# Scores, head products and u products moved to other places in the loop of a graph layer kernel

**Profiler page.** One profiled execution on the slowest core, in us unless ns is written; L12 is line 12 of the kernel. 1 busy time (PEld: TensorE's weight loads), 2 busy tenths in 40 slices (PEclk: granted clock), 3 DMA queues, 4 the chain that ended last, 5 costly groups with the idle time before them and its releaser, 6 DMA issues.

```text
span 415.8 us, 5443 instructions
## 1 busy us (share of the span) xinstructions
PE 385.1 (93%) x1964; PEld 330.4 (79%) x1964; DVE 256.3 (62%) x727; ACT 144.9 (35%) x313; POOL 121.6 (29%) x159
## 2 busy tenths in 40 slices
PE   4999999999999999899999999999999999988840
PEld 3778899898888998878889989778998888756730
DVE  6878855454674443884674348837744487566863
ACT  3321421521234243222336433223455234054162
POOL 3501030210024400243548000746380002283045
PEclk9999999999999999999999999999999999999985
DMA  8100000300002300603434004344240040106024
GB/s 221 39 2 0 2 0 0 104 0 2 0 25 77 102 2 0 204 0 76 86 105 124 26 19 123 104 99 92 88 129 27 0 123 16 39 9 95 1 76 127
DMA packets 26943, 24.54 MB, mean 59 GB/s; under 512 B 2978, under 2 KB 20260, under 8 KB 26916
## 3 DMA queue, kind: packets, MB, share of 16 engines
q1 hardware_dynamic: 23348, 17.90, 14.0%
q0 software_dynamic: 2752, 6.29, 7.4%
q10 hardware_dynamic: 816, 0.00, 0.1%
HBM read 15.28 MB, written 8.91 MB: 58 GB/s over the span
## 4 chain that ended last, share of the span: by engine, by line
PE 75%; DVE 15%; ACT 4%; POOL 3%; issue 1%; DMA 1%; SPq 0%; DVEq 0%; POOLq 0%; ACTq 0%
PE left L769 21%; PE yps L701 18%; PE left L791 15%; PE att L701 6%; PE yps L734 5%; DVE tv L1244 3%; PE att L757 2%; POOL rstd L401 2%; ACT r L531 2%; PE att L798 1%; PE yps L1019 1%; DVE smg L1311 1%; DVE tv L1238 1%; DVE y L1219 1%; DMA r<-in_adj_dram 1%
## 5 line engine op out<-in xcount | busy, mean ns | idle before, releaser
L701 PE MATMUL yps<-rh,kth 128*128 128x384 f32 x192 | 65.1, 339 | 0.0
L701 PE MATMUL yps<-rh,ktl 128*128 128x384 f32 x192 | 64.3, 335 | 0.0
L701 PE MATMUL yps<-rl,kth 128*128 128x384 f32 x192 | 64.3, 335 | 0.0
L1202 DVE TENSOR_TENSOR ktl<-left,kth 128x512 fp32r<-128x512 f32 x32 | 22.0, 689 | 37.1 <-ACT kth L524 37.0
L1210 DVE TENSOR_TENSOR y2l<-yps,y2h 128x256 fp32r<-128x256 f32 x32 | 13.5, 422 | 50.8 <-ACT y L547 50.7
L387 POOL CAST xh<-xraw 128x512 fp32r<-128x512 f32 x15 | 10.3, 688 | 106.2 <-DMA xraw<-in_x_dram 88.4
L701 PEld LDWEIGHTS yps<-rh,kth 128*128 128x128 f32 x192 | 36.1, 188 | 0.6 <-issue 0.2
L701 PEld LDWEIGHTS yps<-rl,kth 128*128 128x128 f32 x192 | 36.1, 188 | 0.4
L546 ACT ACTIVATE y2h<-yps 128x256 fp32r<-128x256 f32 x32 | 12.3, 384 | 69.2 <-PE yps L701 69.0
L701 PEld LDWEIGHTS yps<-rh,ktl 128*128 128x128 f32 x192 | 36.0, 188 | 0.0
L524 ACT ACTIVATE kth<-left 128x512 fp32r<-128x512 f32 x32 | 19.0, 593 | 37.5 <-PE left L769 37.5
(11 more groups left out here) (297 smaller groups left out, 935.0 us busy)
## 6 DMA issues: line engine op xcount, KB each, us to landing
xraw<-in_x_dram SPq DMA_DIRECT2D x16, 256.0 KB, 4.1
x_rows<-y SPq DMA_DIRECT2D x12, 256.0 KB, 2.1
r<-x_rows SPq DMA_DIRECT2D x3, 1024.0 KB, 7.9
out_dram<-r SPq DMA_DIRECT2D x12, 256.0 KB, 2.3
u_rows_d<-tv SPq DMA_DIRECT2D x6, 256.0 KB, 2.1
r<-in_adj_dram SPq DMA_DIRECT2D x4, 256.0 KB, 4.0
out_dram<-xraw SPq DMA_DIRECT2D x4, 256.0 KB, 2.3
r<-u_rows_d,small POOLq DMA_INDIRECT x12, 5.6
```

Source lines behind the costliest of these rows:

```text
L701: mm = pe.matmul(out_ap, l, r, start=(i == 0), stop=(i == len(todo) - 1))
L1202: dve.tensor_tensor(ktl[:, b % 2, j, :], left[(j - 1) % 2][:, :], kth[:, b % 2, j, :].bitcast(F32), ALU.subtract).then_inc(left_free, 1)
```

**Starting point.**

| what | value |
|---|---|
| median of 3 runs | 419.89 us (419.4 to 422.24) |
| the profiled execution's own time | 417.55 us |
| span of its profile | 415.8 us |
| TensorE matmuls (PE) busy | 385.1 us, 93% |
| VectorE (DVE) busy | 256.3 us, 62% |
| ScalarE (ACT) busy | 144.9 us, 35% |
| GpSimd (POOL) busy | 121.6 us, 29% |
| mean granted clock of TensorE | 0.982 |

**Computes.**

```
h = x @ fc_in_w.T + fc_in_b                     # x is 16 x 512 x 128
repeat 8 times:                                 # Euler steps
    h = h + 1/8 * (alpha/2 * (adj @ h - h) + h @ w_eff - h + x)
x = layernorm(x + h)
q, v = x @ W_lin.T, x @ W_val.T                 # 4 heads of 32
e = a . leaky_relu(q[src] + q[dst]) + log(adj[src, dst] + 1e-8)   # 256 edges
attn = softmax of e over the edges of one src
y[src] += attn * v[dst]
out = layernorm(x + y @ W_out.T)
```

**Patch.** No operation is added or dropped. Within the loop body of chunks 1 to 3, on TensorE, ScalarE and VectorE alike: x's third turn moves ahead of the third batch's first left product; the ends of b = 3 are turned with those of b = 2; the second `lin` stands between the two left products of b = 3; `scores` and x's fourth turn stand ahead of the third y products; the head products stand between the halves of the last y products; u's tiles stand ahead of S's third tile. VectorE's softmax is cut in two, with a y split between, and its weighting and edge sums are spread among the last y splits.

```diff
@@ -618,6 +618,8 @@
                 y_copy(c, 0, 1)
                 if c >= 2:
                     normalise(1, c - 2, 0, r2)
+                if attend:
+                    xt_copy(c, 2)
                 baby_hi(c, 2, 1)
                 if c >= 2:
                     normalise(1, c - 2, 1, r2)
@@ -634,13 +636,13 @@
                 if c >= 2:
                     normalise(1, c - 2, 2, r2)
                 if attend:
-                    xt_copy(c, 2)
                     gather_hi(c - 1, 2, att[0][:, :], gh[:, 0, :])
+                    gather_hi(c - 1, 3, att[1][:, :], gh[:, 1, :])
                 else:
                     xt_copy(c, 3)
                 baby_hi(c, 3, 1)
                 if attend:
-                    gather_hi(c - 1, 3, att[1][:, :], gh[:, 1, :])
+                    lin(c - 1, 1, *att)
                 baby_hi(c, 3, 2)
                 if head:
 
@@ -648,11 +650,9 @@
                     act.activation(log_c, a_edge, ACT.Ln, bias=log_eps).then_inc(logs, 1)
                     act.activation(small[:, 94:95], ones[:, 0:1], ACT.Exp)
                 if attend:
-                    lin(c - 1, 1, *att)
-                y_copy(c, 2, 0)
-                if attend:
                     xt_copy(c, 3)
                     exponential(c - 1)
+                y_copy(c, 2, 0)
                 y_copy(c, 2, 1)
                 if c >= 2:
                     normalise(1, c - 2, 3, r2)
@@ -664,7 +664,7 @@
                 for t in range(NT):
                     act.wait_ge(left_free, LEFT_JOBS * c + S_JOB + t + 1)
                     act.activation(sh[:, t, :], y1[:, t, :], ACT.Copy).then_inc(s_hi, 1)
-                    if attend and t == 2:
+                    if attend and t == 1:
                         for i in range(ET):
                             u_copy(c - 1, i)
 
@@ -907,6 +907,9 @@
                     pe.wait_ge(pow_lo, 3 * NT)
                 rights(c, 0, 0)
                 rights(c, 0, 1)
+                if attend:
+                    pe.wait_ge(xt_free, CB * c + 2)
+                    turn_x(c, 2)
                 baby(c, 2, 1, p1h, p1l)
                 if head:
                     pe.wait_ge(rows_copied, 1)
@@ -914,7 +917,7 @@
                 baby(c, 2, 2, p2h, p2l)
                 if attend:
 
-                    pe.wait_ge(xt_free, CB * c + 2)
+                    pe.wait_ge(xt_free, CB * c + 3)
                     pe.wait_ge(ends_added, ET * c)
                     turn_ends(c - 1, 0)
                     turn_ends(c - 1, 1)
@@ -934,12 +937,11 @@
 
                     pe.wait_ge(v_copied, 2 * c - 1)
                     pe.wait_ge(q_leaky, 2 * c - 1)
-                    turn_x(c, 2)
                     turn_ends(c - 1, 2)
+                    turn_ends(c - 1, 3)
                 baby(c, 3, 1, p1h, p1l)
                 if attend:
-                    pe.wait_ge(xt_free, CB * c + 3)
-                    turn_ends(c - 1, 3)
+                    lin(c - 1, 1, gh, gl, att)
                 baby(c, 3, 2, p2h, p2l)
                 if head:
                     pe.wait_ge(xt_free, CB)
@@ -948,24 +950,22 @@
                         mm = pe.matmul(att[0][0:2 * BABY, t * P:(t + 1) * P], u012[:, t, :], ident[:, :], start=True, stop=True)
                     mm.then_inc(u012_turned, 1)
                 else:
-                    lin(c - 1, 1, gh, gl, att)
-                rights(c, 2, 0)
-                if attend:
                     scores(c - 1, att[0])
 
                     pe.wait_ge(v_copied, 2 * c)
                     turn_x(c, 3)
+                rights(c, 2, 0)
                 rights(c, 2, 1)
                 if head:
                     turn(1, BABY)
                 rights(c, 3, 0)
-                rights(c, 3, 1)
-                if head:
-                    u_step(2, p3h, p3l)
-                else:
+                if attend:
 
                     pe.wait_ge(xt_free, CB * (c + 1))
                     attention(c - 1, *att)
+                rights(c, 3, 1)
+                if head:
+                    u_step(2, p3h, p3l)
                 s_tile(c, 0)
                 s_tile(c, 1)
                 if head:
@@ -974,10 +974,10 @@
                     for i in range(ET):
                         mm = pe.matmul(att[0][:, i * P:(i + 1) * P], log_rep[:, i, :], ident[:, :], start=True, stop=True)
                     mm.then_inc(log_row_ready, 1)
-                s_tile(c, 2)
                 if attend:
                     u_tile(c - 1, 0)
                     u_tile(c - 1, 1)
+                s_tile(c, 2)
                 s_tile(c, 3)
                 if head:
 
@@ -1302,16 +1302,23 @@
                 sm(cc, 3, dve.tensor_tensor_scan(smg[:, ::-1], seg[:, E:0:-1], smf[:, ::-1], LOWEST, ALU.add, ALU.max))
                 dve.tensor_tensor(smg[:, :], sme[:, :], smg[:, :], ALU.subtract).then_inc(sm_step, 1)
 
-            def softmax_sum(cc):
+            def softmax_total(cc):
 
                 dve.wait_ge(sm_exp, cc + 1)
                 sm(cc, 5, dve.tensor_tensor_scan(smg[:, :], same[:, :], smf[:, :], 0.0, ALU.mult, ALU.add))
 
                 sm(cc, 6, dve.tensor_tensor_scan(sme[:, ::-1], seg[:, E:0:-1], smg[:, ::-1], LOWEST, ALU.add, ALU.max))
+
+            def softmax_weights(cc):
+
                 sm(cc, 7, dve.reciprocal(smg[:, :], sme[:, :]))
                 dve.tensor_tensor(attn_h[:, :], smf[:, :], smg[:, :], ALU.mult)
                 sm(cc, 8, dve.tensor_tensor(sme[:, :], smf[:, :], smg[:, :], ALU.mult))
                 dve.tensor_tensor(attn_l[:, :], sme[:, :], attn_h[:, :].bitcast(F32), ALU.subtract).then_inc(attn_ready, 1)
+
+            def softmax_sum(cc):
+                softmax_total(cc)
+                softmax_weights(cc)
 
             def body(c, attend):
                 head = not attend
@@ -1391,6 +1398,8 @@
                     edge_onehots()
                 else:
                     add_ends(c - 1)
+                if attend:
+                    xt_lo(c, 2)
                 baby_lo(c, 2, 1)
                 if head:
                     xt_lo(c, 2)
@@ -1413,21 +1422,22 @@
                     stage(ROW(1), BABY, u012[:, :, 0:BABY])
                     xt_lo(c, 3)
                 else:
-                    xt_lo(c, 2)
                     gather_lo(c - 1, 2, att[0][:, :], gh[:, 0, :], gl[:, 0, :])
+                    gather_lo(c - 1, 3, att[1][:, :], gh[:, 1, :], gl[:, 1, :])
                 baby_lo(c, 3, 1)
                 if attend:
-                    gather_lo(c - 1, 3, att[1][:, :], gh[:, 1, :], gl[:, 1, :])
+                    leaky(c - 1, 1, att[0])
                 baby_lo(c, 3, 2)
                 if head:
                     u_copy(1)
                     node_counts(range(PAIRS))
                 else:
-                    leaky(c - 1, 1, att[0])
+                    softmax_max(c - 1, att[0][:, 0:E])
+                    xt_lo(c, 3)
+                    softmax_total(c - 1)
                 y_split(c, 2, 0, attend)
                 if attend:
-                    xt_lo(c, 3)
-                    softmax_max(c - 1, att[0][:, 0:E])
+                    softmax_weights(c - 1)
                 y_split(c, 2, 1, attend)
                 if head:
                     dve.wait_ge(u_turned, 2)
@@ -1438,16 +1448,17 @@
                     ins.then_inc(log_rep_ready, 1)
                     node_counts(range(PAIRS, NT))
                     node_rows()
-                else:
-                    softmax_sum(c - 1)
+                if attend:
+                    attend_values(c - 1, 0, att[0][:, :], v_weighted)
                 y_split(c, 3, 0, attend)
+                if attend:
+                    attend_values(c - 1, 1, att[1][:, :], v_weighted)
+                    sum_edges(c - 1, 0)
                 y_split(c, 3, 1, attend)
                 if head:
                     u_copy(2)
                 else:
-                    for p in range(2):
-                        attend_values(c - 1, p, att[p][:, :], v_weighted)
-                        sum_edges(c - 1, p)
+                    sum_edges(c - 1, 1)
                 s_add(c, 0)
                 s_split(c, 0)
                 s_add(c, 1)
```

More of the change, by code:

```diff
@@ L961, in body @@
                 rights(c, 3, 0)
+                if attend:
+                    pe.wait_ge(xt_free, CB * (c + 1))
+                    attention(c - 1, *att)
                 rights(c, 3, 1)
@@ L964, in body @@
                     u_step(2, p3h, p3l)
-                else:
-                    pe.wait_ge(xt_free, CB * (c + 1))
-                    attention(c - 1, *att)
                 s_tile(c, 0)
```

**After the run.** The edit hardly moved the run time (+0.45%).

The changed kernel took 421.63 us (median of 20 runs, 420.29 to 423.88), the kernel before 419.92 us (20 runs, 418.5 to 423.06). The ratio is 1.0045, 95% interval 1.0027 to 1.0064: slower by 0.45%, about 1.9 us. The profiled execution took 421.37 us. Of the 24 executions of the kernel before that were measured beside the experiments one, 424.1 us at a mean clock of 0.970, was in a slower state of the chip and stands in no comparison.

The account below looks back on a forecast made before the run. TensorE was taken to bound the loop, so only its idle time could be won: -3.0 (softmax waits) + 0.5 (S's first tile) + 0.8 (lin) = -1.7 us, giving 418.2 us, range 416.4 to 420.8.

Parts of the forecast that it names:

- The waits for the softmax weights: Attention products on TensorE: all three waits, 1.9 us of them in chunk 1, should go, -3.0 us.
- The second half of the last y products: Directly before S's first tile: its copy and split come 0.1 to 0.2 us late in each of three chunks, +0.5 us.
- The second lin products: Lin products, now gated by the gathers of b = 3: +0.4 us in chunks 2 and 3, +0.8 us.
- The step that failed: U's products in the loop: the sum gave their earlier start no term.
- the strongest way to slower: U's products ask for low parts 2.8 us sooner, behind sums over edges: TensorE waits about 1.5 us per chunk; then 422.7 us.

**Why the prediction was wrong.**

The main cause: the change lets TensorE ask for u's products one S tile (2.8 us) sooner, and in chunk 2 one of their operands is not there: `avl`, the low part of the weighted values. GpSimd makes it behind two splits of the next chunk's x, whose load lands late. TensorE idled 2.8 us there (0.34 us in the kernel before) and then ran about 6.8 us at half clock, 3.4 us of work lost. With the one order in GpSimd's program turned round, the changed kernel took 415.11 us, 6.5 us less than the 421.6 us that the change brought and with neither the wait nor the half clock behind it, and 4.4 us less than the kernel before.

The forecast was 418.2 us, within 416.4 to 420.8 us, and faster by 1.7 us; the kernel took 421.63 us and became slower by about 1.9 us. It stayed within 1%, as forecast, but on the other side. Point by point:

- The waits for the softmax weights, 3.0 us, would all go: so it was in the first trace of the changed kernel. In its second trace one of 0.6 us was left in chunk 1, and one of 0.5 and of 0.6 us in the traces of the two variants that kept GpSimd's order (u's tiles put back; matmuls in the gap). In all three GpSimd's split of x ran beside the softmax's last instructions, and one of 0.42 us took 1.5 us. The term is -2.4 to -3.0 us, and the prediction had no price for GpSimd beside VectorE, though 1.4 us of the 1.9 us wait that it counted came from there.
- The second half of the last y products now borders on S's first tile, +0.5 us: right. Three gaps of 0.14 to 0.15 us stand there, 0.44 us in all.
- The second lin products would wait 0.4 us in chunks 2 and 3: right, 0.44 us in each.
- The step that failed is the one that left u's products out of the sum. The prediction named an earlier u as the strongest way to slower, 1.5 us in each chunk behind VectorE's sums over edges, and gave slower by over 1% a chance of 0.07. The queue was the wrong one: VectorE was on time, and chunks 1 and 3 had no such wait. It was GpSimd's queue, in the one chunk where its x load came late. The row for it was in the trace of before: a 0.34 us wait for `avl` in chunk 2, and GpSimd's splits of x right ahead of it. An operand that is waited for, however shortly, has no slack, so moving its reader 2.8 us ahead costs nearly 2.8 us: with u's tiles put back the wait was 0.4 us, with them ahead 2.8 us, and it grew by 2.4 us.
- The sum counted a wait of TensorE at its length. The clock behind it cost as much again. With 12 needless matmuls in the gap the clock stayed at its full level, and the kernel took 419.04 us, by the ratios 2.5 us less than without them, though it computed more.

The rows of the trace before that bear on the step that failed, TensorE's wait (total us, times, longest us) and GpSimd's timeline in chunk 2:

```profile
PE att L701 <- POOL avl L470: 0.3, 1, 0.3
```

```profile
264.62 1.28 POOL L389 TENSOR_TENSOR xl<-xraw,xh 128x512 fp32r<-128x512 f32 x1
265.87 2.98 POOL L470 TENSOR_TENSOR avl<-tv,avh 128x512 fp32r<-128x512 f32 x2
```

In numbers, from the first two traces: -3.0 (softmax waits) +0.9 (lin) +0.4 (S's first tile) +2.4 (u) +3.4 (clock) is +4.1 us. From TensorE's first left product of chunk 1 to its first product behind the loop the two traces have 244.7 and 248.4 us, 3.8 us more; with GpSimd's order turned round in the changed kernel the same stretch took 242.2 us, 6.3 us less. What follows the loop took 49.4 to 50.5 us in all eight traces.

The medians differ by only 1.7 us (1.9 us by the ratio), as many executions of the kernel before took longer than its profiled ones (417.6 and 418.6 us, with a median of 419.9). The clock explains a part of it. The first trace of the kernel before has a mean clock of 0.982, but the median of its executions beside the experiments is 0.978: some 3.4 us more at half clock, by my estimate 1.7 us. Its second profile had such 3.4 us behind its 1.9 us wait in chunk 1. Taken off the 4.1 us, this leaves 2.4 us. Where the clock fell in the executions that were not profiled is not on record, so this part is an estimate, and the rest stays open.

Was the idea good without the move of u? With u's tiles put back behind S's third tile, and everything else as changed, the kernel took 416.84 us against 419.51 us for the kernel before, ratio 0.9919 (0.9894 to 0.9944). But the change is not needed for such a gain: the kernel before with only GpSimd's order turned round took 415.97 us. With that order in both, the change is worth 415.97 to 415.11 us, and the intervals of the two (0.9874 to 0.995 and 0.9855 to 0.9923) overlap: no difference is shown.

**What to carry to other kernels.**

Before a reader is moved ahead, look up who makes its operand and what stands before that work in its engine's queue: work for the next stage that waits on a load must not stand ahead of work that the busiest engine needs now. Any wait on that operand in the old trace, even 0.3 us in one iteration of three, says that its slack is zero there, and each iteration must be looked at by itself. And a gap of two microseconds or more on TensorE in a kernel that is otherwise dense is to be priced with the half clock that can follow it: here 2.5 us by the measured times and 3.4 us by the clock column, behind a gap of 2.8 us.

**What the runs showed of the hardware.**

- The clock falls after short gaps. A wait of 2.8 us in two parts (2.0 and 0.8 us, with 0.9 us of matmuls between) went with 6.8 us at 0.50 in both traces of the changed kernel. In one the fall came as the second part ended, and TensorE was busy throughout the 6.8 us; in the other it came just before the second part. A wait of 1.9 us was followed by 3.4 us at 0.50 in one trace of the kernel before and by nothing in the other.
- The same work and the same waits do not always bring the same clock. In the tail TensorE's waits are equal within 0.1 us in all eight traces (the longest is 1.7 us), yet before its last matmul the clock was at half for nothing in two of them, 3.4 us in two and 6.8 us in four, for a time behind the loop of 49.4 to 50.5 us.
- VectorE and GpSimd slow each other. VectorE's 128x256 subtraction and products took 0.42 us alone and 0.69 to 1.51 us while GpSimd split x. Beside VectorE's scans it mattered who came first: GpSimd's split of `avl` took 1.28 us where it started 0.11 us ahead of a scan and 1.65 us where it started 0.12 us behind one, and two scans beside it took 2.3 us instead of 1.27 us both times. The Trainium skill, page "Trainium Architecture — The Big Picture", section "What this means for kernel authors", says that these two engines share a port pair that one of them holds at a time; the stretched rows agree with it.
